# A fused layernorm, scan and ternary matmul: seven groups in the weight stage, two statistics chains ahead of a transfer, two statistics ahead of the first evictions

**Profile.** The page is one execution under the profiler, slowest core; times in us unless marked ns, Lnnn a source line. Parts: engine busy times, 40 slices in busy tenths (PEclk is TensorE's granted clock), DMA queues, the critical chain, the costliest instruction groups (busy, mean ns, idle before and its releaser), DMA issues.

```text
span 543.9 us, 8281 instructions; the slowest of 8 cores (535.8 to 543.9 us)
## 1 busy us (share of the span) xinstructions
PE 467.0 (86%) x2323; PEld 223.9 (41%) x2323; DVE 341.8 (63%) x516; ACT 215.8 (40%) x183; POOL 150.3 (28%) x536
## 2 busy tenths in 40 slices
PE   0020489999939999999999999999999999999997
PEld 0010134545424444444444545454545444545443
DVE  2633497969737574857576767666666757573633
ACT  0477395745434334252506070706161615242000
POOL 0400236331634051414233232323241415150000
PEclk9999999999979999999999999999999999999999
DMA  7999980264464948585777667676858584843212
GB/s 225 341 331 344 303 217 1 78 218 112 117 144 152 209 156 219 149 221 156 221 158 213 174 183 205 189 199 174 215 164 224 160 228 155 232 145 88 107 49 116
DMA packets 72048, 99.15 MB, mean 182 GB/s; under 512 B 57090, under 2 KB 57090, under 8 KB 65986
## 3 DMA queue, kind: packets, MB, share of 16 engines
q1 hardware_dynamic: 71328, 97.53, 61.3%
q0 software_dynamic: 384, 1.05, 1.2%
q10 hardware_dynamic: 292, 0.05, 0.1%
HBM read 52.48 MB, written 33.55 MB: 158 GB/s over the span
## 4 chain that ended last, share of the span: by engine, by line
PE 57%; DMA 15%; SPq 10%; issue 4%; POOLq 4%; DVE 4%; ACT 3%; DVEq 2%; POOL 0%; ACTq 0%
PE pu L714 44%; DMA wbuf<-wt 6%; DMA xnT<-wbuf 5%; PE pu L686 5%; PE pab L673 4%; SPq L265 4%; SPq L257 3%; DMA y<-sx 3%; DVE bst L439 2%; ACT wbuf L337 2%; DMA sx<-x 1%; SPq L270 1%; DVEq L441 1%; PE pu L732 1%; PE pu L727 1%
## 5 line engine op out<-in xcount | busy, mean ns | idle before, releaser
L455 DVE SCALAR_TENSOR_TENSOR sx<-pu,scl,sx 128x512 f32<-128x512 f32 x212 | 158.0, 748 | 147.1 <-PE pu L714 80.0
L714 PE MATMUL pu<-wbuf 128*128 128x512 f16 x896 | 204.7, 379 | 0.0
L714 PE MATMUL pu<-wbuf,xnT 128*128 128x512 f16 x672 | 154.2, 379 | 0.0
L714 PEld LDWEIGHTS pu<-wbuf 128*128 128x128 f16 x896 | 87.5, 98 | 103.3
L714 PEld LDWEIGHTS pu<-wbuf,xnT 128*128 128x128 f16 x672 | 65.6, 98 | 79.6
L439 DVE BATCH_NORM_STATS2 bst<-sx 128x6 f32<-128x512 f32 x128 | 78.8, 678 | 14.4 <-DMA sx<-x 14.2
L337 ACT ACTIVATE wbuf<-sx,nmr,yr 128x2048 f16<-128x2048 f32 x26 | 54.3, 2088 | 37.6 <-DMA xnT<-wbuf 31.2
L840 POOL TENSOR_SCALAR uu<-mv 128x1 f32<-128x1 f32 (+1 forms) x29 | 10.1, 348 | 209.5 <-DVE mv L443 201.1
L344 ACT ACTIVATE sx<-sx,nmr,p1r 128x2048 f32<-128x2048 f32 x32 | 66.9, 2093 | 2.4
L686 PE MATMUL pu<-wbuf,xnT 128*128 128x512 f16 x256 | 57.9, 379 | 3.7 <-DVE wbuf L490 2.0
L356 ACT ACTIVATE sa<-pab,bab_s 64x256 f32<-64x256 f32 x16 | 7.5, 468 | 117.8 <-PE pab L673 117.8
(11 more groups left out here) (62 smaller groups left out, 309.6 us busy)
## 6 DMA issues: line engine op xcount, KB each, us to landing
sx<-x SPq DMA_DIRECT2D x32, 1024.0 KB, 6.5
y<-sx SPq DMA_DIRECT2D x63, 512.0 KB, 3.7
wbuf<-wt SPq DMA_DIRECT2D x15, 1024.0 KB, 30.3
wbuf<-wt SPq DMA_DIRECT2D x2, 512.0 KB, 33.5
xnT<-wbuf SPq DMA_TRANSPOSE x52, 3.5
wab_s<-wab POOLq DMA_DIRECT2D x1, 512.0 KB, 12.7
y<-sx SPq DMA_DIRECT2D x2, 256.0 KB, 2.5
wocv<-wo POOLq DMA_DIRECT2D x1, 256.0 KB, 14.6
```

What stands on the lines that cost most here:

```text
L455: vector.scalar_tensor_tensor(out, bank(b), scl[:, :], out, OP.mult, OP.add).then_inc(s_ev, 1)
L714: ins = tensor.matmul(bank(b), left(p, lname, c), right(rname, c, h), start=(fresh and c == 0), stop=(state is None and c == HC - 1), skip ...
```

**Old kernel.**

| | us |
|---|---|
| median of three runs | 548.14 |
| the three runs | 548.14, 543.38, 548.69 |
| profiled execution, its own time | 545.46 |
| profiled execution, span of the slowest core | 543.9 |
| spans of the eight cores | 535.8 to 543.9 |

**Task.**

```python
# per core: x is [4096, 2048]; Wa, Wb [64, 2048]; Wout [2048, 64]; weight [2048, 2048]
xn = layernorm(x)
a = tanh(xn @ Wa.T + ba);  b = tanh(xn @ Wb.T + bb)          # [4096, 64]
h[t] = a[t] * h[t-1] + b[t]                                  # scan over the 4096 rows
attn = xn + h @ Wout.T + bout
scale = mean(abs(weight))
w_t = clip(round(weight / (scale + 1e-10)), -1, 1)           # ternary
ffn = xn @ (w_t * scale).T + bias
y = x + attn + ffn
```

**Change tried.** Six edits. (1) TensorE's ternary stage takes seven groups, the seventh being the third quarter of tile 1, in the PSUM tile that the transposes also use; the transposes of tile 2 therefore wait for the first eviction. (2) VectorE rounds five chunks and ScalarE eleven, before six and ten; the first chunk's second step waits for one half of the first step at a time. (3) VectorE's statistics of tiles 2 and 3 stand two chunks later, those of tiles 4 and 5 (the third pair) ahead of the first evictions, and those of tiles 7 and 6 a little earlier among the plain groups. (4) GpSimd makes the chains of tiles 2 and 3 one at a time, and those of tiles 7 and 6 (the fourth pair) before it waits for the 14th group and issues the two transfers of `wo2`. (5) ScalarE's norm of tile 7 stands ahead of the residual step of tile 5. (6) Two transposes stand elsewhere among the plain groups.

```diff
--- before.py
+++ after.py
@@ -36,15 +36,19 @@
 N_AA = len(ABS_ACT) + 2
 N_AD = len(ABS_DVE) + 2
 
-RND_DVE = [0, 3, 6, 9, 12, 15]
+RND_DVE = [0, 4, 8, 12, 15]
 RND_ACT = [c for c in range(NCH) if c not in RND_DVE]
 
 
 
 
 
-PLAIN = [(t, q) for t in range(3) for q in range(NQ)] + [(3, 2), (3, 3), (3, 0), (3, 1)]
+PLAIN = ([(1, 2)] + [(0, q) for q in range(NQ)] + [(1, 0), (1, 1), (1, 3)]
+         + [(2, q) for q in range(NQ)] + [(3, 2), (3, 3), (3, 0), (3, 1)])
 NPL = len(PLAIN)
+NFIRST = 7
+PBANK = [6] + [i % NBANK for i in range(NPL - 1)]
 
 
 
@@ -136,7 +140,7 @@
         two_i = sb("two_i", [128, 2], I32)
         shi = sb("shi", [128, 2], I32)
         pu = e(nc.psum_tensor("pu", [128, NBANK * QW], F32))
-        ptr = e(nc.psum_tensor("ptr", [128, 1024], F16))
+        pt = e(nc.psum_tensor("pt", [128, QW], F32))
         pab = e(nc.psum_tensor("pab", [128, 512], F32))
 
         s_x = [sem(f"s_x{i}") for i in range(NSX)]
@@ -177,6 +181,9 @@
         s_v = sem("s_v")
         block = e(nc.Block())
 
+        ptr = pt[:, :].bitcast(F16)
         def wslot(c):
             return wbuf[:, c * D:(c + 1) * D]
 
@@ -204,6 +211,8 @@
             return xnT[:, (t % 4) * D + lo:(t % 4) * D + hi]
 
         def bank(b):
+            if b == NBANK:
+                return pt[:, :]
             return pu[:, b * QW:(b + 1) * QW]
 
         def sfac(n, i):
@@ -316,7 +325,8 @@
             scalar.dma_start(out=xs(5)[64:65, :], in_=bi_d[:, :]).then_inc(s_bi, 16)
 
             def norm(t):
-                scalar.wait_ge(s_stats, POS[t] + 1 if t >= TURNED else t // 2 * 2 + 2)
+                scalar.wait_ge(s_stats, POS[t] + 1 if t >= TURNED or t in (2, 3) else
+                               t // 2 * 2 + 2)
                 if t == 3:
 
                     scalar.wait_ge(s_tern, NCH + 1)
@@ -346,7 +356,7 @@
 
             def evict_T(t, half):
                 scalar.wait_ge(s_tr, 2 * POS[t] + half + 1)
-                scalar.copy(xT(t, half * HD, (half + 1) * HD), ptr[:, :]
+                scalar.copy(xT(t, half * HD, (half + 1) * HD), ptr
                             ).then_inc(s_xnT, 1)
 
             def gates(n):
@@ -417,14 +427,17 @@
                     resid(a)
                     evict_T(b, 0)
                     evict_T(b, 1)
+                    if n == 2:
+                        norm(7)
                     resid(b)
                 else:
                     norm(a)
                     resid(a)
                 gates(n)
                 states(n)
-                if TURNED // 2 <= n + 1 < NP:
+                if 4 <= n + 1 < NP:
                     norm(b + 2)
+                if 3 <= n + 1 < NP:
                     resid(b + 2)
 
         @block.vector
@@ -459,7 +472,7 @@
                 t, q = PLAIN[u]
                 vector.wait_ge(s_v, POS[t] + 1)
                 vector.wait_ge(s_unit, u + 1)
-                add_to(xs(t, q * QW, (q + 1) * QW), u % NBANK)
+                add_to(xs(t, q * QW, (q + 1) * QW), PBANK[u])
 
             def take(p, k):
                 t, lo = target(p, k)
@@ -552,20 +565,18 @@
             vector.drain()
             vector.reciprocal(inv[:, :], scl[:, :]).then_inc(s_inv, 1)
             vector.drain()
-            for lo in (0, HD):
+            for i, lo in enumerate((0, HD)):
                 vector.tensor_scalar(wint[:, lo:lo + HD], wslot(0)[:, lo:lo + HD],
                                      inv[:, :], None, OP.mult).then_inc(s_rnv, 1)
-            for i, lo in enumerate((0, HD)):
-                vector.wait_ge(s_rnv, 2)
+                vector.wait_ge(s_rnv, i + 1)
                 vector.tensor_scalar(wpart(0, lo, lo + HD), wint[:, lo:lo + HD],
                                      -1.0, 1.0, OP.max, OP.min).then_inc(s_tern, 1)
             for c in range(NCH):
                 if c > 0:
                     ternary(c)
-                if c == 3:
+                if c == 5:
                     stats(2)
-                elif c == 6:
+                elif c == 8:
                     stats(3)
                 elif c == 13:
                     scan(0)
@@ -575,29 +586,28 @@
 
                 if c + 2 in RND_DVE:
                     rounded(c + 2)
-            for u in range(6):
-                plain(u)
             stats(4)
             stats(5)
+            for u in range(NFIRST):
+                plain(u)
+            plain(7)
             for c in range(0, HC, 2):
                 t1(c)
-            plain(6)
-            plain(7)
             scan(1)
             t3(0)
             t3(2)
             plain(8)
             plain(9)
+            stats(ORD[6])
             t3(4)
             t3(6)
             plain(10)
+            stats(ORD[7])
             plain(11)
-            stats(ORD[6])
-            stats(ORD[7])
             vector.wait_ge(s_T, 8)
             t2(0)
+            t2(2)
             plain(12)
-            t2(2)
 
             plain(13)
             t2(4)
@@ -654,6 +664,9 @@
                     tensor.wait_ge(s_xnb, POS[t] + 1)
                 if POS[t] > 0 or half > 0:
                     tensor.wait_ge(s_xnT, 2 * POS[t] + half)
+                if t == 2 and half == 0:
+                    tensor.wait_ge(s_ev, 1)
                 for c in range(8):
                     lo = half * HD + 128 * c
                     ins = tensor.transpose(ptr[:, 128 * c:128 * (c + 1)],
@@ -677,7 +690,7 @@
 
             def plain_part(u, lo, hi):
                 t, q = PLAIN[u]
-                b = u % NBANK
+                b = PBANK[u]
                 if lo == 0:
                     if b in used:
                         tensor.wait_ge(s_ev, used[b])
@@ -690,7 +703,7 @@
             def plain_mix(u):
                 t, q = PLAIN[u]
                 tensor.wait_ge(s_hsb, t // 2 + 1)
-                tensor.matmul(bank(u % NBANK), hA[:, (t % 4) * TT:(t % 4 + 1) * TT],
+                tensor.matmul(bank(PBANK[u]), hA[:, (t % 4) * TT:(t % 4 + 1) * TT],
                               wocv[:, q * QW:(q + 1) * QW], start=False, stop=True
                               ).then_inc(s_unit, 1)
 
@@ -771,14 +784,14 @@
             for c in range(NCH):
                 if c == 0:
                     tensor.wait_ge(s_tern, 1)
-                    for u in (0, 1, 4, 5):
+                    for u in (1, 2, 5, 6):
                         plain_part(u, 0, 1)
                     tensor.wait_ge(s_tern, 2)
-                    for u in (2, 3):
+                    for u in (3, 4, 0):
                         plain_part(u, 0, 1)
                 else:
                     tensor.wait_ge(s_tern, c + 2)
-                    for u in range(6):
+                    for u in range(NFIRST):
                         plain_part(u, c, c + 1)
                 if c == 6:
                     tensor.wait_ge(s_wabl, 16)
@@ -786,17 +799,17 @@
             tensor.wait_ge(s_brow, 1)
             tensor.wait_ge(s_hrow, 1)
             tensor.wait_ge(s_wol, 16)
-            for u in range(6):
+            for u in range(NFIRST):
                 plain_mix(u)
             turn(2, 0)
-            plain(6)
+            plain_part(7, 0, HC)
             turn(2, 1)
-            plain_part(7, 0, HC)
-            turn(3, 0)
             plain_part(7, HC, NCH)
             plain_mix(7)
+            turn(3, 0)
+            plain_part(8, 0, HC)
             turn(3, 1)
-            plain_part(8, 0, NCH)
+            plain_part(8, HC, NCH)
             gate(1)
             plain_part(9, 0, NCH)
             plain_mix(8)
@@ -868,14 +881,17 @@
                 g.tensor_scalar(hA[64:65, i * TT:(i + 1) * TT], ones[64:65, :],
                                 inv[64:65, :], None, OP.mult)
             g.drain().then_inc(s_hrow, 1)
-            chain(2, 3)
+            chain(2, 2)
+            chain(3, 3)
             chain(4, 5)
+            for t in ORD[TURNED:TURNED + 2]:
+                chain(t, t)
 
             g.wait_ge(s_unit, 14)
             g.wait_ge(s_T, 8)
             g.dma_start(out=wo2[0:64, :], in_=wo_d[:, HD:D]).then_inc(s_wo2, 16)
             g.dma_start(out=wo2[64:128, :], in_=wo_d[:, HD:D]).then_inc(s_wo2, 16)
-            for t in ORD[TURNED:]:
+            for t in ORD[TURNED + 2:]:
                 chain(t, t)
 
     return nc
```

**Predicted.** TensorE sets the end, its 8.23 us wait before the fourth pair's gate product hanging on GpSimd's order. Gains of 7 + 1.3 + 0.3, about 8.5 us, give 539.5 us, range 535 to 544.

**After the run.** The edit saved 1.3% of the run time.

The changed kernel took 539.26 us (median of 4 runs, 538.48 to 541.33), beside 546.01 us for the kernel before (4 runs, 543.38 to 548.69): a ratio of 0.9873, with a 95% interval of 0.9835 to 0.9911. Some executions of any kernel here fall into a slower state of the chip, and every ratio compares only those outside it, so that it need not be the quotient of the two medians beside it. The profiled execution took 541.33 us, 4.1 us less than the 545.46 of before; its slowest core spanned 539.7 us (before 543.9), the mean of the eight cores 536.4 (before 540.0). It is the slowest of the four: in the other three the mean of the eight cores was 533.9, 534.0 and 534.6 us.

A forecast was written before the change was run, and what follows sets the result against it.

The forecast's parts named there:

- a risk of 1 us: Earlier statistics fall in VectorE's 3.39 us idle before the first eviction; the first transpose waiting for it risks 1 us.
- the gate product comes 7 us earlier: Fourth pair's gate product on TensorE: starts near 153 us against 160.15, as chains finish before about 130; 7 us.
- 1.3 us more for the clock: Matmuls behind the fourth pair's wait: 1.3 us more gained for the clock, since a 1.90 us idle cost none.
- the second gate's wait stays: TensorE's wait at the gate product after the fourth pair's: the 1.90 us follows the first wait and stays.
- The seventh group, forecast as 1 us on the way and 0.3 at the end: Ternary stage: 3.6 us of matmuls moved in fill perhaps 1 us of idle, partly in the 7 us; 0.3 in total.

**Why the prediction was right in its time, and where its sum was wrong.**

**The main cause.** The changed kernel is faster because TensorE waits less before the gate product of the fourth pair (tiles 7 and 6): 4.2 us in place of 8.2 (mean of eight cores), and it arrives there 1.4 us earlier. Each tile of the pair needs a chain on GpSimd, then a norm on ScalarE, then transposes by DMA, and the second norm (tile 6) writes the buffer that the first transposes (tile 7) read. In the kernel before, GpSimd issued two small weight transfers first, and the second norm waited 5.68 us for its chain and started at 153.02 us. In the changed kernel both chains are done at 136.6, and the second norm starts at 147.10 and waits for the first transposes (the slowest core of each). With the chains and the norm of tile 7 put back and everything else of the change kept, the wait was 8.15 us and the ratio to the kernel before 0.9997 (0.9968 to 1.0026).

**It takes two parts together, which the prediction did not see.** It held that GpSimd's order was the cause, with the rest worth a few tenths. But the early chains alone, in the kernel before, gave 1.003 (1.000 to 1.006), and the rest alone gave the 0.9997 above. GpSimd has three things to do one after another, two chains of 7 to 10 us and the transfers, and three orders or starts failed:

- transfers first (the kernel before): the second norm waits for a chain;
- transfers last but late (the early chains alone): they go out at 143.9 us into transposes issued at 141.3, and the later of these lands only after 11.8 us (core 1; 8.3 to 12.2 on the eight cores);
- transfers between, with late statistics (that kernel with the transfers moved between the chains): the second chain ends at 149.2 (core 1), and the second norm waits 5.92 us for it; the ratio was 0.9997 (0.9966 to 1.0027).

In the changed kernel the first of these chains starts at 117.3 us, against 125.6 where only the order was changed, because the statistics of tile 7 are taken 8 us earlier (how much of that is their place in VectorE's order, and how much the earlier load of the tile, was not tried apart). Then both chains and the transfers (137.3) are out before the transposes at 139.7. That these statistics are what the order needs is read from the traces; no run moved them back alone. The statistics of the third pair, which the prediction booked only as a risk of 1 us, are needed for another reason: with them put back behind the first evictions the ratio was 0.9977 (0.9951 to 1.0003), since TensorE waited 3.4 us for the norm of tile 4.

**The step "the gate product comes 7 us earlier".** Right in mechanism and binding link, a little large in size: 5.4 us in the mean (6.1 if the two slowest cores are set side by side, 160.15 against 154.05). Forecast was that the chains are done before about 130, and that the first transposes leave near 140 and land by 145, behind the stores. The chains were done at 136.6, the transposes left at 139.7 and landed at 147. What was missing is a place for the weight transfers: behind the chains, these two of 128 KB went out at 137.3, and were in flight together with 1 MB of stores and the transposes. With the transfers moved ahead of the second chain, the second norm followed the transposes' issue by 6.1 us and not 7.5, and the gate product came 1.6 us earlier. The Trainium skill, in DMA: Bandwidth & Descriptors, section "Issuing engines are not separate DMA queues", says that DMAs started by different engines run on the same 16 DMA engines and interleave; that agrees with these runs, where transfers issued by GpSimd stretched the landing of SyncE's transposes. The later of the first two took 4.7 to 5.0 us on the eight cores with the transfers out of the way, 5.7 to 7.4 in the changed kernel, and 8.3 to 12.2 where they came 2 to 3 us behind the first transpose.

**The step "1.3 us more for the clock".** Wrong, and by its sign: the time lost to the clock was 1.8 us before and 2.1 after. The prediction reasoned that a shorter idle would keep the clock, since one idle of 1.90 us had. But the wait that was left, 4.2 us, did not keep it on any core, and in the kernel before much of the low stretch had cost nothing, because it fell into the idle time. The granted clock (the third number from the end of each row) of the kernel before, core 3, in stretches of 2 us, TensorE at work again from 160.15:

```profile
156.00:158.00 2.00, 0.00 (x0) 0.00 (x0) 1.93 (x5) 1.30 (x1) 0.00 (x0) 0.52 0.79 153
158.00:160.00 2.00, 0.00 (x0) 0.00 (x0) 0.84 (x2) 0.00 (x0) 0.99 (x4) 0.50 0.57 109
160.00:162.00 2.00, 1.85 (x9) 1.31 (x10) 0.00 (x0) 0.00 (x0) 1.14 (x6) 0.50 0.46 57
162.00:164.00 2.00, 2.00 (x13) 1.29 (x11) 0.00 (x0) 0.46 (x1) 1.14 (x7) 0.77 0.87 221
```

and of the changed kernel, core 0, at work again from 154.05:

```profile
154.00:156.00 2.00, 1.95 (x14) 1.61 (x15) 0.70 (x2) 0.00 (x0) 0.98 (x4) 0.77 1.07 152
156.00:158.00 2.00, 2.00 (x8) 0.91 (x6) 0.00 (x0) 0.94 (x2) 1.11 (x6) 0.50 0.88 274
158.00:160.00 2.00, 2.00 (x9) 0.84 (x8) 0.53 (x1) 0.00 (x0) 1.12 (x7) 0.87 0.87 358
```

Level 0.50 is 1.2 GHz, 1.00 is 2.4 GHz. The same views in stretches of 0.5 us over all eight cores give the means: before, the clock was low for 8.1 us, 4.5 of them idle time and 3.6 work; in the changed kernel for 4.7 us, 0.7 of them idle and 4.0 work. The wait halved and the low stretch shortened, but only in the part that was free. A shorter wait still does pay: with the transfers moved between the chains the wait was 2.6 us, four of the eight cores kept the clock behind it, and the mean loss fell to 1.0 us.

**The step "the second gate's wait stays".** It grew, from 0.7 to 1.4 us in the mean, and on two cores of eight TensorE lost the clock behind it (3.53 us for the gate product of core 0 behind 2.31 us idle). Of the 5.4 us, 0.3 go to the clock of the step above, 0.6 to this wait and 0.5 to what follows it, and 4.0 last. Why the wait grew is not shown.

**The seventh group, forecast as 1 us on the way and 0.3 at the end.** About right in size: the arrival is 1.4 us earlier, of all edits but GpSimd's order together, and with the chains late nothing of it was left at the end. The feared 1 us wait of the first transposes for the first eviction was 0.19 us.

**Why the total still fitted.** In part by luck. The forecast gain of 8.5 us was taken from 548.14, the median of three runs; the kernel before had 546.01 over four. 539.26 measured against 539.5 forecast is a gain of 6.75 us, within an interval of 4.9 to 9.0; the traces carry about 4. Two errors, a gain too large and a starting time too high, cancelled in part. The profiled execution of the changed kernel was its slowest, with a mean span of the cores of 536.4 us where the other three had 533.9 to 534.6, so the gain is more than the traces' 4 us, and nearer to 6; which waits those other executions spared is open.

**What to carry to other kernels.**

When several jobs on one slow engine feed a late consumer, no single place in their order may be right: a reordering pays only when the whole group starts early enough, so look for what feeds its first job and move both: here either part alone gave 1.003 and 0.9997, both together 0.9873. Before moving a transfer, look at what is in flight where it will land, on any engine's queue. And do not book a clock gain for a wait that is only halved: ask how much of the low stretch fell into the idle time, where it was free. From 8.2 to 4.2 us the wait gave back nothing of the clock; at 2.6 us half of the cores kept it.

**What the runs showed of the hardware that was not expected.**

- In the kernel before with GpSimd's two chains put ahead of its two small transfers, these were issued at 143.9 us, 2.6 us behind transposes, and landed only after 6.3 and 11.0 us, where they took 3.2 and 4.0 us in the kernel before; the transposes took 6.7 and 11.8 us to land in place of 4.3 and 4.7 (core 1 of each).
- The clock fell behind waits of very different length. Behind 2.2 to 3.0 us at the fourth pair's gate product some cores kept it and others did not: with the transfers moved between the chains, 1.91 us for the product behind 2.23 us idle and 3.33 us behind 2.32; with the third pair's statistics put back, 1.91 us behind 2.97. The Trainium skill, in TensorE: Matmul & The Clock Gate, section "What's actually happening", calls the number of slow matmuls at the start of a kernel "run-variable". Here it is a wait in the middle of a kernel, and the time lost behind it ranged from 1.6 to 2.9 us over the eight cores of one execution of the changed kernel, which agrees in kind.
- GpSimd stood 2.8 to 6.0 us between issuing the transfers and starting a chain whose statistics were ready, with nothing in the profile that it waited for (all cores of four kernels that have this order, 5.0 at most in the kernel before). Its small steps on 128x1 took 0.19 us at some times and about 1 us at others.
